# Routed rows sorted into blocks of 128 by expert, in a cross-attention and mixture-of-experts kernel

## The diff under test

- The router's two choices of each token are found for all 8 items at once. A matmul with a strictly triangular matrix of ones counts, for every token, how many tokens before it chose the same expert; from the counts each expert gets as many blocks of 128 rows as it needs, and every (token, choice) a row in a table of 23 blocks. 23 is enough for any routing of 2048 rows to 8 experts.
- GpSimd writes the rows of `xn2` to that table in DRAM with 16 indirect DMAs (one per choice and item, 128 rows of 512 bytes each), 6 in slot 16 and 10 in slot 17 of its stream. The table is set to zero beforehand.
- SyncE reads the expert that owns each block into a register and loads that expert's three 128x128 matrices for the block; it then loads the sorted rows in 6 groups of 4 (the last of 3) blocks.
- A group is 4 transposes, 8 up matmuls and 4 down matmuls, all of 128x128x128 in plain float32, with no split. Its output goes to a second table in DRAM. After the last group GpSimd fetches with 16 indirect DMAs, for each token, its two rows; DVE weights and adds them.
- The order of the blocks becomes: 4 dense blocks of chunk 0, 6 expert groups, 4 dense blocks of chunk 1. Blocks are issued from slot 20 on. The split of `xn2` and the split of the experts' weights on GpSimd are gone, the split of `h` moves to ACT and DVE, and the causal mask of the last two passes moves from GpSimd to TensorE.

```diff
...
+    NS = 2 * B + NE - 1
+    NG = (NS + 3) // 4
...
         y_out = x_sb
-        gates_dram = nc.dram_tensor("gates_dram", (NC, 4 * NE, P), F32, kind="Internal").ap()
+        xs_dram = nc.dram_tensor("xs_dram", (NS * P, D), F32, kind="Internal").ap()
+        ys_dram = nc.dram_tensor("ys_dram", (NS * P, D), F32, kind="Internal").ap()
...
-        BLOCKS = [(c, j) for c in range(NC) for j in (*range(ND, NJ), *range(ND))]
...
+        BLOCKS = [("dense", 0, j) for j in range(ND)] + [("experts", g) for g in range(NG)] + [("dense", 1, j) for j in range(ND)]
+        NB = len(BLOCKS)
+        E0 = BLOCKS.index(("experts", 0))
+        L0 = BLOCKS.index(("dense", 0, ND - 1))
+        EARLY = {NI + GAP + 3: (0,), NI + GAP + 4: (1,), NI + GAP + 5: (2,), NI + GAP + 6: (3,), NI + GAP + 7: (4,)}
...
+        PE_MASKED = NI - 2
+        WEIGHTS = {4: (0,), 5: (1,), 6: (2,), 7: (3,)}
+        SENT = [(k, b) for b in range(B) for k in range(2)]
+        SEND_AT = {NI + GAP - 1: (0, 6), NI + GAP: (6, 16)}
+        def blocks_of(g):
+            return range(4 * g, min(4 * g + 4, NS))
...
+            def expert_weights(g):
+                sp.wait_ge(owner_set, 1)
+                for j in blocks_of(g):
+                    row = sp.value_load(owner_i[0:1, j:j + 1], min_val=0, max_val=(NE - 1) * P)
+                    sp.dma_start(ew[:, j, :], expert_w[bass.DynSlice(row, P), :]).then_inc(ew_in[g], 16)
+            def sorted_in(g):
+                sp.wait_ge(xs_out, 16 * len(SENT))
+                sp.wait_ge(sk_ready, 2 * NI)
+                js = blocks_of(g)
+                sp.dma_start(xs[:, js[0]:js[-1] + 1, :],
+                             xs_dram.rearrange("(j p) d -> p j d", p=P)[:, js[0]:js[-1] + 1, :]).then_inc(xs_in[g], 16)
+            def sorted_out(g):
+                sp.wait_ge(ye_sb, g + 1)
+                js = blocks_of(g)
+                sp.dma_start(ys_dram.rearrange("(j p) d -> p j d", p=P)[:, js[0]:js[-1] + 1, :],
+                             y_sb[:, g % 2, 0:len(js) * D].rearrange("p (j d) -> p j d", d=D)).then_inc(ys_out[g % 2], 16)
             for f in range(2):
                 terms_high(f)
...
                 at(terms_low, SPLIT_AT.get(n))
                 at(max_rows, item_at(n - 1))
                 at(sum_rows, item_at(n - 3))
-                at(gates_out, GATE_T.get(n))
-                for c, part in GATES_AT.get(n, ()):
-                    gates_in(c, part)
+                if n == NI + GAP:
+                    expert_weights(0)
+            expert_weights(1)
+            expert_weights(2)
+            sorted_in(0)
+            sorted_in(1)
+            for g in range(2, NG):
+                if g > 2:
+                    expert_weights(g)
+                sorted_in(g)
+            for g in range(NG):
+                sorted_out(g)
             for c in range(NC):
                 for t in range(2):
                     sp.wait_ge(y_ready, 4 * c + 2 * t + 2)
...
+            def send_rows(lo, hi):
+                if lo == 0:
+                    pool.wait_ge(rows_set, 1)
+                    pool.wait_ge(xs_zero, 16)
+                    pool.wait_ge(ln2_ready, B)
+                for k, b in SENT[lo:hi]:
+                    n = B * k + b
+                    pool.indirect_dma_start(xs_dram[:, :], bass.IndirectOffsetOnAxis(ap=row_i[:, n:n + 1], axis=0),
+                                            xn2[:, b, :], None).then_inc(xs_out, 16)
+            def fetch_rows():
+                for t in range(2):
+                    pool.wait_ge(ys_out[t], 16 * (NG // 2))
+                pool.wait_ge(pv_done, 2 * NI)
+                for b in range(B):
+                    for k in range(2):
+                        n = B * k + b
+                        pool.indirect_dma_start(yg[:, k, b, :], None, ys_dram[:, :],
+                                                bass.IndirectOffsetOnAxis(ap=row_i[:, n:n + 1], axis=0))\
+                            .then_inc(yg_in[b], 16)
...
@@ -557,19 +634,19 @@
             clear_v()
             set_ones(1)
             for n in range(SLOTS):
-                at(mask_probs, self_at(n - 3), 1)
+                at(mask_probs, self_at(n - 3) if n - 3 - GAP < PE_MASKED else None, 1)
                 at(rstd_a, self_at(n - 6))
                 for j in WEIGHTS.get(n, ()):
                     split_weights(j)
-                at(mask_probs, self_at(n - 2), 0)
+                at(mask_probs, self_at(n - 2) if n - 2 - GAP < PE_MASKED else None, 0)
                 at(normalise, item_at(n - 4))
-                at(split_x, X_OF.get((n, 0)) if n > 4 else None)
                 at(add_bo, n - 2 if 2 <= n < NP + 2 else None)
                 at(rstd2, cross_at(n - 5))
                 at(apply2, cross_at(n - 5))
                 at(add_x2, self_at(n - 7))
-                at(split_h, H_OF.get((n - 1, 1)))
-                at(split_h, H_OF.get((n, 0)))
+                if n in SEND_AT:
+                    send_rows(*SEND_AT[n])
...
+            def take_y(g):
+                act.wait_ge(down_ready, E0 + g + 1)
+                if g >= 2:
+                    act.wait_ge(ys_out[g % 2], 16 * (g // 2))
+                n = P * len(blocks_of(g))
+                act.copy(y_sb[:, g % 2, 0:n], f_ps[:, 0:n]).then_inc(ye_sb, 1)
...
+            def moe_squares(c):
+                for t in range(4):
+                    act.wait_ge(moe_sum, 4 * c + t + 1)
+                    act.wait_ge(*((ss_m, 4 * c + t) if 4 * c + t else (ss_f, 4)))
+                    b = 4 * c + t
+                    act.activation(junk[:, :], moe[:, b, :], ACT.Square, accum_out=ss[:, 2, b:b + 1]).then_inc(ss_m, 1)
...
@@ -886,11 +972,19 @@
                     pe.wait_ge(max_done, 4)
                 if half == 0:
                     pe.wait_ge(neg_in[i % 2], 16 * (i // 2 + 1))
+                causal = i >= PE_MASKED
+                if causal:
+                    for n in range(2):
+                        pe.matmul(t_ps[:, 4 * P * n:4 * P * (n + 1)].rearrange("p (r k) -> p r k", r=R),
+                                  causal_bf[:, :],
+                                  ident_bf[:, :].rearrange("p (a k) -> p a k", a=1).broadcast_to([P, R, P]),
+                                  start=True, stop=False, skip_group_check=True)
                 for r in range(R):
                     for n in range(2):
                         of = terms[rows32(2 * (1 - half) + n), i // 2 % NT, r]
                         at_c = P * (R * n + r)
-                        mm = pe.matmul(t_ps[:, at_c:at_c + P], of[:, 1, c], of[:, 0, c], start=True, stop=True)
+                        mm = pe.matmul(t_ps[:, at_c:at_c + P], of[:, 1, c], of[:, 0, c], start=not causal, stop=True,
+                                       skip_group_check=causal)
                 mm.then_inc(sk_ready, 1)
...
+                if B <= i < PE_MASKED:
...
+            def count_places():
+                pe.wait_ge(both_set, 1)
+                pe.wait_ge(consts, 5)
+                pe.wait_ge(v_ready, 2 * NP)
+                pe.matmul(f_ps[:, 0:B * NE].rearrange("p (b e) -> p b e", b=B), upper_bf[:, :], both_bf[:, :, :],
+                          start=True, stop=False, skip_group_check=True)
+                for b in range(B):
+                    n = B - b
+                    mm = pe.matmul(f_ps[:, NE * (b + 1):NE * (B + 1)].rearrange("p (b e) -> p b e", b=n), ones_bf[:, :],
+                                   both_bf[:, b:b + 1, :].broadcast_to([P, n, NE]),
+                                   start=False, stop=(b == B - 1), skip_group_check=True)
+                mm.then_inc(placed, 1)
+            def sorted_transpose(g):
+                pe.wait_ge(xs_in[g], 16)
+                pe.wait_ge(*((xe_sb, g) if g else (maxrow_ready, NI)))
+                for t, j in enumerate(blocks_of(g)):
+                    mm = pe.transpose(x_ps[:, cols(t)], xs[:, j, :], ident[:, :])
+                mm.then_inc(xe_full, 1)
+            def up_free(J):
                 if J < 2:
                     pe.wait_ge((max_done, exp_done)[J], 2 * NI)
                 else:
                     pe.wait_ge(*up_taken(J - 2))
-                pe.wait_ge(wsplit, 2 * (SPLIT_RANK[j] + 1))
-                hi, lo = (hT_hi, hT_lo) if j < ND else (xn2T_hi, xn2T_lo)
+            def up_experts(J, g):
+                pe.wait_ge(xe_sb, g + 1)
+                pe.wait_ge(ew_in[g], 16 * len(blocks_of(g)))
+                up_free(J)
+                for n in range(2):
+                    for t, j in enumerate(blocks_of(g)):
+                        at_c = 4 * P * n + P * t
+                        mm = pe.matmul(hu_ps[J % 2][:, at_c:at_c + P], ew[:, j, cols(n)], xsT[:, g % 2, cols(t)],
+                                       start=True, stop=True)
+                mm.then_inc(up_ready, 1)
+            def up_dense(J, c, j):
+                if j == 0:
+                    pe.wait_ge(hsplit, 2 * (c + 1))
+                up_free(J)
```

(157 more changed lines are left out.)

282 lines of the change are left out of this document (115 added, 167 removed).

## The computation

```python
x = x + xattn(layernorm(x), ctx)
xn = layernorm(x)
h = xn + rmsnorm(self_attention(xn) @ wo, attn_norm_w)
dense = h + rmsnorm(silu(h @ w1) * (h @ w3) @ w2, ff_norm_w)      # 128 -> 512 -> 128
probs = softmax(xn @ router_w)                                    # 8 experts
topw, topi = top_k(probs, 2)
g = silu(einsum('td,edh->eth', xn, ew1)) * einsum('td,edh->eth', xn, ew3)   # 128 -> 128
eo = einsum('eth,ehd->ted', g, ew2)
moe = rmsnorm(sum(topw * eo[topi]), moe_norm_w)
out = x + dense + moe
```

## Baseline

| | |
|---|---|
| time, median of 3 runs | 192.32 us (189.59 to 193.82) |
| profiled execution: its time, its span | 190.68 us, 188.9 us |
| PE (TensorE matmul) busy | 160.1 us (85%), 1617 matmul records |
| PE busy from 138.0 to 178.3 us | 39.06 of 40.30 us, granted clock 1.00 |
| DVE busy | 121.0 us (64%) |
| ACT busy | 83.1 us (44%) |
| POOL (GpSimd) busy | 106.0 us (56%) |
| POOL busy from 123.9 to 129.0 us | 4.76 of 5.10 us |
| mean granted clock of TensorE | 0.948 |

### One profiled run, no edit

How to read it: one execution, slowest core, us unless ns; L and a number is a source line. 1 busy time by engine, 2 the same in 40 slices (tenths; PEclk the granted TensorE clock), 3 DMA queues, 4 the chain that set the end, 5 groups by cost and what they waited for, 6 DMA issues and landing times. The chain is left out here.

```text
span 188.9 us, 4393 instructions
## 1 busy us (share of the span) xinstructions
PE 160.1 (85%) x1617; PEld 114.6 (61%) x1617; DVE 121.0 (64%) x218; ACT 83.1 (44%) x217; POOL 106.0 (56%) x199
## 2 busy tenths in 40 slices
PE   7687895799888998998599977759979999999990
PEld 2345453466565655554366555528868888888870
DVE  5639674437857597866974656776657348876354
ACT  2221474245566334656242765534153272622360
POOL 6640999334679996868563449999426324200053
PEclk9999999859999999999955999999999999999997
DMA  5858359400005023130410014350910000010001
GB/s 178 267 178 282 86 167 302 152 14 9 15 19 182 17 72 127 46 135 10 154 45 2 19 27 153 138 180 17 406 43 0 0 3 0 0 56 0 3 2 57
DMA packets 11926, 16.85 MB, mean 89 GB/s; under 512 B 1472, under 2 KB 8448, under 8 KB 11648
## 3 DMA queue, kind: packets, MB, share of 16 engines
q1 hardware_dynamic: 11040, 13.61, 20.7%
q10 hardware_dynamic: 864, 2.95, 5.3%
HBM read 8.53 MB, written 0.56 MB: 48 GB/s over the span
## 5 line engine op out<-in xcount | busy, mean ns | idle before, releaser
L1093 DVE TENSOR_REDUCE negmax<-s_ps 128x8 f32<-128x1024 f32 x30 | 36.5, 1217 | 22.1 <-PE s_ps L868 21.8
L655 ACT ACTIVATE probs<-t_ps 128x1024 f32<-128x1024 f32 x32 | 32.7, 1023 | 37.1 <-PE t_ps L893 37.1
L868 PEld LDWEIGHTS s_ps<-terms 31*128 31x128 f32 x240 | 17.6, 207 | 18.4 <-issue 11.0
L868 PE MATMUL s_ps<-terms 31*128 31x128 f32 x240 | 22.1, 307 | 4.5 <-DMA terms<-parts 3.0
L893 PE MATMUL t_ps<-terms 32*128 32x128 f32 x256 | 23.4, 305 | 0.9 <-DMA terms<-maxrow 0.9
L909 PE MATMUL o_ps<-probs,v_flat 128*32 128x128 f32 x512 | 22.2, 295 | 0.8 <-POOL probs L488 0.7
L488 POOL TENSOR_SCALAR_AFFINE_SELECT probs<-probs 128x1024 f32<-128x1024 f32 x16 | 17.7, 1111 | 7.7 <-ACT probs L655 5.9
L893 PEld LDWEIGHTS t_ps<-terms 32*128 32x128 f32 x256 | 18.8, 206 | 2.6 <-issue 1.3
L1101 DVE RECIPROCAL rl<-l_sb 128x128 f32<-128x128 f32 x16 | 15.1, 946 | 7.8 <-DMA l_sb<-o_sb 6.2
L495 POOL TENSOR_TENSOR on<-o_sb,rl 128x256 f32<-128x256 f32 x16 | 11.6, 727 | 14.8 <-DVE rl L1101 14.8
L481 POOL TENSOR_SCALAR ms<-ss 128x1 f32<-128x1 f32 (+2 forms) x15 | 4.7, 310 | 22.4 <-ACT junk L703 21.8
(11 more groups left out here) (191 smaller groups left out, 359.4 us busy)
## 6 DMA issues: line engine op xcount, KB each, us to landing
terms<-parts SPq DMA_DIRECT2D x15, 256.0 KB, 2.6
terms<-parts SPq DMA_DIRECT2D x16, 128.0 KB, 2.1
probs<-gates_dram SPq DMA_DIRECT2D x2, 1024.0 KB, 6.0
gate_rows<-gates_dram SPq DMA_DIRECT2D x2, 768.0 KB, 4.3
l_sb<-o_sb SPq DMA_DIRECT2D x32, 32.0 KB, 1.8
gate_w<-in_gate ACTq DMA_DIRECT2D x1, 768.0 KB, 5.7
up_w<-in_up ACTq DMA_DIRECT2D x1, 768.0 KB, 4.2
down_w<-in_down ACTq DMA_DIRECT2D x1, 768.0 KB, 5.6
```

The costliest lines, as they stand in the source:

```text
L655: act.activation(probs[:, i % 2, P * h:P * (h + 8)], t_ps[:, :], ACT.Exp, scale=SCALE)\
L868: mm = pe.matmul(s_out[:, at_c:at_c + P], of[:, 0, c], of[:, 1, c], start=not causal, stop=True, skip_group_check=causal)
L1093: dve.tensor_reduce(negmax[:, i % 2, 8 * half:8 * (half + 1)], max_bank(u)[:, :].rearrange("p (h k) -> p h k", h=8), AX_X, ALU.max, negate ...
```

## Timing with the edit

Change in run time: +17.6%.

| | before | after |
|---|---|---|
| time, median (range) of 4 runs each | 190.95 us (187.18 to 193.82) | 222.07 us (220.43 to 228.78) |
| span of the profiled execution | 188.9 us | 218.3 us |
| PE busy | 160.1 us | 151.5 us |
| last TensorE product ends | 183.8 us | 190.3 us |

The kernel became slower: ratio 1.176, 95% interval 1.151 to 1.201. The ratio leaves out the slow runs (two of four before, one of four after; 188.4 and 221.5 us are the means of the rest), so it is not the quotient of the medians. TensorE has less to do and the span is 29.4 us longer. The page of the changed kernel shows what is new in it: the DMA queue that GpSimd feeds in software (q0), and two groups of 16 indirect DMAs that hold GpSimd 0.95 to 0.99 us each.

The account below looks back on a forecast made before the run. TensorE was taken to bound the replaced part, saving 18.5 us, but sends delay dense blocks to 136, the last store comes at 171.5, fetches reach 190 plus 1.8, then 8 us: span near 199.5, time 203 us (192 to 216).

Parts of the forecast that it names:

- TensorE's saving: Expert blocks on TensorE: 23 sorted blocks cost about 18.5 us where 16 expert blocks held 37, saving 18.5 us.
- The price of an indirect DMA: On GpSimd: 1.15 us each, an estimate from 0.74 us (one-column operation) and 1.8 us (32 KB DMA landing).
- what the sends do to the attention: Sixteen sends cost GpSimd 18 us; three normalisations slip, and the attention's last comes near 136 instead of 134.5 us.
- A term put at nothing: Attention to dense blocks: the first dense block starts at 136 us, the time forecast for the attention's last normalisation.
- Smaller terms of the same miss: After 136 us: dense blocks to 145.5, last down 168.5, copy and store 171.5, fetches 18.4 us, end 8 us.
- The fetches at the end: After the 171.5 us store: sixteen serial fetches take 18.4 us, to 190, plus 1.8 to land, hiding the second dense chunk.
- Part of that work had run in waits: TensorE during the attention: the experts no longer fill its gaps from 114 us on; no separate size given.
- The clock: Rival raised for the experiments: TensorE at half clock, 1.2 GHz, over much of 109 to 152 us; no chance given.
- The prediction's way to no change: GpSimd: 0.74 us per DMA, sends slip into waits, dense work near 131, about 191 us; within 2% had 0.16.

## Afterwards

### Why the prediction was wrong

The direction was right and the size was not: 203 us (192 to 216) was forecast, 222.07 us was measured.

**The main cause of the outcome.** The change made the kernel slower because it put 32 indirect DMAs, issued one after another by GpSimd, on the path that sets the end. With the 16 DMAs that send the rows left out the kernel took 211.13 us instead of 222.07; with the 16 that fetch the results replaced by two plain DMAs 208.68 us; with both 195.95 us. That is 26.1 of the 31.1 us by which the medians of the kernel before and the changed one differ.

**TensorE's saving: right.** It was said that the 23 sorted blocks cost 18.5 us of TensorE time where the experts had held 37. A group of four blocks took 3.27 us, 18.8 us in all.

**The price of an indirect DMA: nearly right.** 1.15 us was taken as an estimate between 0.74 us, a GpSimd operation on one column, and 1.8 us, the landing of a 32 KB DMA. Each held GpSimd for about 0.95 us and followed the last at 1.26 us (sends) and 1.25 us (fetches). The 16 fetches took 19.8 us instead of 18.4. The median fetch landed 2.5 us after its issue began. The Trainium skill, "DMA: Bandwidth & Descriptors", section "Anatomy of one DMA — SWDGE (gpsimd) path", fits the time of a DMA from GpSimd as about 2.0 us plus its bytes at 436 GB/s, which gives an estimate of 2.15 us for 64 KB; the trace's 2.5 us is a little above. That is a latency of each, and says nothing of how closely one can follow another, which is what counted here.

**The step that failed: what the sends do to the attention.** The prediction priced 16 sends at 18 us of GpSimd, and then let them move the attention's last normalisation by only 1.5 us, from 134.5 to 136, although it said that the last three slip behind them. It came at 145.72. Without the sends it came at 135.73, so the sends alone cost 10.0 us (11.7 if both executions are counted from the last normalisation ahead of the sends). The path can be read in the trace. Six sends (113.90 to 121.48) stand ahead of a mask, and TensorE waits 3.91 us for it. Ten more (124.70 to 137.16) stand ahead of a normalisation, and TensorE waits 8.66 us for that, until 138.79. Behind this wait, in TensorE's own stream, stood the probabilities times V of the last pass, whose inputs and output bank had been ready at 130.9; it ran at 139.94. Only then could the last pass go through its copy, its DMA, its reciprocal (144.69) and its normalisation (145.72). On DVE that reciprocal, waiting for the DMA, stood in turn ahead of the split of the first pair of `h` (146.51), which the first dense block needs. One engine's stall was passed to a second and a third by the order of their streams.

**A term put at nothing.** The prediction let the first dense block start together with the last normalisation, at 136. It came 2.9 us behind it, at 148.65 with the sends and at 138.66 without them. So the first dense product was 12.7 us later than forecast: 10.0 by the sends, 2.7 by this step.

**Smaller terms of the same miss.** From the start of the dense chunk to the end of the last expert group 32.5 us were forecast (136 to 168.5) and about 35 were taken (148.65 to 183.6), in part because the first dense block ran at 1.2 GHz: the granted clock was 0.50 from 148 to 152 us. The end after the last fetched rows were used took 9.8 us instead of 8. Over the forecast that makes 12.7 to the first dense block, 2.5 to the last expert group, 0.4 for its store (3.4 us, not 3), 1.4 for the fetches and 1.8 for the end: 18.8 us, which is 218.3 - 199.5 of span.

**The fetches at the end: right.** It was said that they come after the last store, that the second dense chunk does not set the end, and that the saving turns into an exposed gather. Two of the chunk's four blocks ran ahead of the last expert products, as forecast, and the rest ended 3.3 us after the first fetch was issued. TensorE's last product ended at 190.3 us, 28.0 us ahead of the end, where it had been 5.1. Two plain DMAs in place of the fetches took off 13.4 us.

**Where the saving went.** With no indirect DMA left the kernel was still 4.2 us slower than before (195.95 against 191.76 us; 6.8 by the lowest times), although TensorE was spared 18 us of expert work. Part of that work had run in waits, as the prediction said: with its blocks merely issued later the old kernel took 198.94 instead of 191.33 us (195.95 against 185.54 by the lowest times), so filling the attention's gaps had been worth 8 to 10 us, which blocks that need the routing's result can't have. Part went to a longer end: without indirect DMAs 15.1 us lie between TensorE's last product (180.1) and the end (195.2), where it had been 5.1, since the weighted sum of all 8 items (181.08 to 186.57) and all norms of the experts now follow the last group. The rest is a later end of the attention: 135.92 against 129.36 us in the old kernel with its blocks issued later. Of these 6.6 us, 4.3 were there already at the last normalisation ahead of the sends (112.14 against 107.88), before the first mask product on TensorE (114.51), so the mask, four times 1.03 us, can be no more than part of the other 2.3. The longer routing on DVE and the clock (0.50 from 122 to 130 us while TensorE was busy 8.00 of 8.00 us) are the other candidates, and executions differ there by chance as well (that normalisation stood at 110.07 and 114.69 in two kernels that are the same up to it); no run separates them.

**The rivals.** The clock was not the main cause: with 51 products that nothing reads, and so at full clock from 138 to 152 us, the kernel took 221.62 us instead of 222.07. The loads of expert weights, a DMA share of 0.51 between 158 and 183.7 us, starved nothing: TensorE was busy 24.62 of 25.70 us. The prediction's way to no change (0.74 us per DMA, and sends that slip into GpSimd's waits) fails on both counts: one followed another at 1.26 us, and GpSimd had been busy 4.76 of 5.10 us between 123.9 and 129.0 us before.

**What was not tried.** The sorted rows were first loaded at 152.37 us, 15.2 us after the last send had been issued (137.16). By the trace some of the sends could thus have stood behind the late normalisations; no run moved them, so what that gives is open.

### What to carry to other kernels

Price a chain of indirect DMAs by its spacing times its count, and see what stands behind each of them in the issuing engine's stream: here 16 of 128 rows took 20 us, and an attention stage of 0.7 us waited behind ten. Work saved on the busiest engine counts only where that work was not filling waits, and only if what replaces it does not have to come after a chain of latencies; ask for every new step what can run beneath it. When a late operation is delayed, follow the delay through the in-order streams of the other engines before assuming that the later ones catch up.

### What the runs showed of the hardware that was not expected

- An indirect DMA of 128 rows of 512 bytes held GpSimd for 0.94 to 0.96 us in 28 of 32 cases, whether it wrote to DRAM or read from it, and the next of a series began about 0.30 us after it.
- Loading a block's owner into a register and issuing the DMA that depends on it took SyncE about 1 us per block: 8 of them lasted 8.05 us in the queue's timeline (from 144.22), other groups of 4 between 3.62 and 4.43 us, 3 plain loads 1.49 us.
